# Causal attention of pairs of heads with the scores in the two halves of the TensorE array, and the high parts of the last 512 probabilities on GpSimd

### What is the reference?

```python
def attn(x, w_q, w_k, w_v, w_o):                 # x (8, 512, 128), w_q (16, 64, 128)
    q = jnp.einsum('ntc,hdc->nhtd', x, w_q)
    k = jnp.einsum('ntc,hdc->nhtd', x, w_k)
    v = jnp.einsum('ntc,hdc->nhtd', x, w_v)
    a = jnp.einsum('nhtd,nhsd->nhts', q, k) / jnp.sqrt(dk)
    a = jnp.where(mask, -jnp.inf, a)             # causal
    a = jax.nn.softmax(a, axis=-1)
    y = jnp.einsum('nhts,nhsd->nthd', a, v)
    return y.reshape(y.shape[0], y.shape[1], -1) @ w_o

x = x + _layernorm(attn(_layernorm(x), w_q, w_k, w_v, w_o))
x = x + _layernorm(two_layers(_layernorm(x), ...))   # local attention and feed-forward, unchanged
```

### What does the change do?

The queries and keys of two heads are now made by two products (`a_qk`), with the 64 rows of one head in partitions 0 to 63 and those of the other in 64 to 127; the multiplied matrix `mh` is gone. The scores contract over 64 rows: the products of the two heads are issued in turns, one on the upper and one on the lower half of the array, into two of four banks, so that a row block of a pair has two steps of buffers where a row block of a head had three. One VectorE instruction takes the maxima of both heads. ScalarE makes the high parts of the first 768 columns, and GpSimd those of the last 512 by a copy of its own, before its subtraction over all 1280. There are four buffers of `prob`; `parts` keeps two and `pt` three. The output of a head has one buffer in the first half of `wide`, and the `turned` list uses the second half. `a_norm` goes head by head. All four engine lists are rewritten in slots of one pair. Longer runs of removed lines are left out; they stand in the kernel above.

```diff
 SCORES = sum(SW)
+HIGH = SCORES - 512
...
+ASLOTS = range(-2, PAIRS_A + 5)
+
+
+def pair_at(p, k):
+
+    return [p + k] if 0 <= p + k < PAIRS_A else []
+
+
+def turned_v(p):
+
+    b, k = divmod(p + 2, PAIRS)
+    return [("v", b, 2 * (k % NT) + k // NT)] if 0 <= b < BATCH else []
+
+
+def turned_x(p):
+    b, s = divmod(p, PAIRS)
+    return [("x", b + 1)] if s == 1 and 0 <= b < BATCH - 1 else []
+
+
+def turned_y(p):
+    return [("y", q) for q in pair_at(p, -3)]
+
+
+def turned_back(p):
+    b, s = divmod(p, PAIRS)
+    return [("back", b - 1)] if s == 3 and 1 <= b <= BATCH else []
+
+
+TURNED = [("x", 0)] + [use for p in ASLOTS for use in turned_v(p) + turned_x(p) + turned_y(p) + turned_back(p)]
 TURN = {use: n for n, use in enumerate(TURNED)}
...
-        bank = [ctx.enter_context(nc.psum_tensor(f"bank{i}", [P, 512], F32)) for i in range(6)]
+        quad = ctx.enter_context(nc.psum_tensor("quad", [P, 2048], F32))
+        bank = [quad[:, 512 * i:512 * i + 512] for i in range(4)]
+        bank += [ctx.enter_context(nc.psum_tensor(f"bank{i}", [P, 512], F32))[:, :] for i in (4, 5)]
...
-        mh = [big[0][:, H * C * n:H * C * (n + 1)].rearrange("p (h c) -> p h c", h=H) for n in range(2)]
+        wqk = [[big[0][:, H * DK * (2 * a + n):H * DK * (2 * a + n + 1)] for n in range(2)] for a in range(2)]
...
-        zt = [mid[0][:, 1024 * n:1024 * n + 1024].rearrange("p (a t) -> p a t", a=2) for n in range(2)]
-        yt = [mid[1][:, T * n:T * n + T] for n in range(2)]
+        qkt = [[[mid[r][:, T * (2 * a + n):T * (2 * a + n + 1)] for n in range(2)] for a in range(2)] for r in range(2)]
...
+            yt = [sa(f"yt_{s}", [P, T], F32R) for s in ("hi", "lo")]
+            prob += [sa(f"prob{n}", [P, SCORES]) for n in (2, 3)]
+            negmax = sa("negmax", [P, 2, NT, 2])
...
             def a_first_norm(b):
                 a_root(n_step, 2 * NT * (b + 1), mv0, vare0, rstd0, n_rstd, b + 1)
+                if b:
+                    pool.wait_ge(t_ps, TURN[("x", b - 1)] + 1)
                 a_normed(lambda j: x1[:, NT * b + j, :], lambda j: xh[:, j, :], mv0, rstd0, xh_ready)
 
+            def a_high(g):
+
+                pool.wait_ge(s_exp, NT * (g // 2 + 1))
+                if g >= 2:
+                    pool.wait_ge(p_turned[(g - 2) % 3], 16 * ((g - 2) // 3 + 1))
+                pool.tensor_copy(parts[g % 2][:, HIGH:SCORES], prob[g % 4][:, HIGH:]).then_inc(p_rest, 1)
+
+            def a_low(g):
+                pool.wait_ge(p_hi, g + 1)
+                pool.wait_ge(p_rest, g + 1)
+                if g >= 2:
+                    pool.wait_ge(p_turned[(g - 2) % 3], 16 * ((g - 2) // 3 + 1))
+                pool.tensor_tensor(parts[g % 2][:, SCORES:], prob[g % 4][:, :], parts[g % 2][:, 0:SCORES],
+                                   ALU.subtract).then_inc(p_lo, 1)
+
             a_first_norm(0)
...
+            for p in ASLOTS:
+                for q in pair_at(p, -1):
+                    a_low(2 * q)
+                    a_high(2 * q + 1)
+                    a_low(2 * q + 1)
+                b, s = divmod(p, PAIRS)
+                if s == 4 and 1 <= b < BATCH:
+                    a_root(e_step, 4 * NT * b, mv, vare, rstd, e_rstd, 2 * b)
+                    a_normed(lambda j: x1[:, NT * (b - 1) + j, :], lambda j: xf[:, NT * (b - 1) + j, :], mv, rstd, e_norm)
+                b, s = divmod(p, PAIRS)
+                if s == PAIRS - 1 and b + 2 < BATCH:
+                    a_first_norm(b + 2)
+                for q in pair_at(p, 0):
+                    a_high(2 * q)
+                b, s = divmod(p, PAIRS)
+                if s == 3 and 1 <= b < BATCH:
                     here = slice(NT * (b - 1), NT * b)
                     a_root(e_step, 4 * NT * b - 2 * NT, mv, vare, rstd, e_rstd, 2 * b - 1)
                     a_normed(lambda j: bk[:, j, :], lambda j: xn[:, j, :], mv, rstd, e_norm)
                     pool.wait_ge(e_norm, 9 * b - 5)
                     pool.tensor_tensor(x1[:, here, :], x1[:, here, :], xn[:, :, :], ALU.add).then_inc(e_norm, 1)
-                if s == 9 and 1 <= b < BATCH:
-                    a_root(e_step, 4 * NT * b, mv, vare, rstd, e_rstd, 2 * b)
-                    a_normed(lambda j: x1[:, NT * (b - 1) + j, :], lambda j: xf[:, NT * (b - 1) + j, :],
-                             mv, rstd, e_norm)
...
-            def a_exp(g, j):
-                n = NT * g + j
+            def a_exp(q, j):
+                n = NT * q + j
                 act.wait_ge(s_max, n + 1)
-                if j == 0 and g >= 2:
-                    act.wait_ge(p_lo, g - 1)
-                act.activation(prob[g % 2][:, SO[j]:SO[j] + SW[j]], bank[n % 3][:, 0:SW[j]], ACT.Exp,
-                               bias=negmax[:, g % 2, j:j + 1]).then_inc(s_exp, 1)
+                if j == 0 and q >= 2:
+                    act.wait_ge(p_lo, 2 * q - 2)
+                for e in range(2):
+                    ex = act.activation(prob[(2 * q + e) % 4][:, SO[j]:SO[j] + SW[j]], bank[2 * (n % 2) + e][:, 0:SW[j]], ACT.Exp,
+                                        bias=negmax[:, q % 2, j, e:e + 1])
+                ex.then_inc(s_exp, 1)
 
             def a_high(g):
                 if g >= 2:
                     act.wait_ge(p_turned[(g - 2) % 3], 16 * ((g - 2) // 3 + 1))
...
+                act.wait_ge(s_exp, NT * (g // 2 + 1))
+                copy(parts[g % 2][:, 0:HIGH], prob[g % 4][:, 0:HIGH]).then_inc(p_hi, 1)
+
+            def a_qk(q, a):
+
+                act.wait_ge(z_ps, 2 * q + a + 1)
+                if q >= 2:
+                    act.wait_ge(s_ps, NT * (q - 1))
+                copy(qkt[q % 2][a][0], bank[5]).then_inc(z_hi, 1)
...
+
+            def a_tail(b):
+                act.wait_ge(a_ps, b + 1)
+                copy(tail[:, :], bank[4]).then_inc(a_sb, 1)
...
+            a_turned(("x", 0))
+            for p in ASLOTS:
+                for use in turned_v(p):
                     a_turned(use)
...
+                for q in pair_at(p, 1):
+                    a_qk(q, 0)
+                for q in pair_at(p, -1):
+                    a_high(2 * q)
+                for use in turned_x(p):
                     a_turned(use)
-                if 0 <= g - WEIGHTS_AT < 3:
-                    attention_weights(0, g - WEIGHTS_AT)
-                if g == HEADS_A + 1:
+                for q in pair_at(p, 0):
+                    a_exp(q, 1)
+                for q in pair_at(p, 1):
+                    a_qk(q, 1)
+                for q in pair_at(p, -1):
+                    a_high(2 * q + 1)
+                for use in turned_y(p):
+                    a_turned(use)
+                for use in turned_back(p):
+                    a_tail(use[1])
+                for q in pair_at(p, 0):
+                    a_exp(q, 2)
+                    a_exp(q, 3)
+                for q in pair_at(p, 1):
+                    a_exp(q, 0)
+                if 0 <= p - WEIGHTS_AT < 3:
+                    attention_weights(0, p - WEIGHTS_AT)
+                if p == PAIRS_A:
                     act.preload_act_table_set("natural_log_exp_and_others")
                     b_five(("x", 0))
-                if g == HEADS_A + 5:
+                if p == PAIRS_A + 3:
                     attention_weights(0, 3)
...
-            def a_max(g, j):
-                n = NT * g + j
+            def a_max(q, j):
+                n = NT * q + j
                 dve.wait_ge(s_ps, n + 1)
...
+                two = quad[:, 1024 * (n % 2):1024 * (n % 2) + 1024].rearrange("p (e n) -> p e n", e=2)
+                dve.tensor_reduce(negmax[:, q % 2, j, :], two[:, :, 0:SW[j]], AX.X, ALU.max, negate=True).then_inc(s_max, 1)
+
+            def a_qk(q, a):
+                dve.wait_ge(z_hi, 2 * q + a + 1)
+                low(qkt[q % 2][a][1], bank[5], qkt[q % 2][a][0]).then_inc(z_lo, 1)
+
+            def a_norm(g):
+                dve.wait_ge(y_ps, g + 1)
+                y = wide[:, 0:NT * VROW].rearrange("p (j n) -> p j n", j=NT)
+                dve.reciprocal(rinv[:, g % 2, :], y[:, :, DK]).then_inc(rinv_ready, 1)
+                dve.wait_ge(rinv_ready, g + 1)
+                dve.tensor_tensor(ysb[:, g // 2 % 2, :, g % 2, :], y[:, :, 0:DK],
+                                  rinv[:, g % 2, :, None].to_broadcast([P, NT, DK]), ALU.mult).then_inc(y_norm, 1)
 
...
+            for p in ASLOTS:
+                if p == PAIRS_A + 3:
                     b_rot_b(0)
                     b_rot_a(0)
                     column_ahead(1)
-                if g == HEADS_A + 6:
+                for q in pair_at(p, 0):
+                    a_max(q, 1)
+                for use in turned_v(p):
+                    a_turned(use)
+                for q in pair_at(p, 1):
+                    a_qk(q, 0)
+                for q in pair_at(p, -2):
+                    a_norm(2 * q)
+                for use in turned_x(p):
+                    a_turned(use)
+                for q in pair_at(p, 0):
+                    a_max(q, 2)
```

(152 more changed lines are left out.)

162 lines of the change are left out of this document (17 added, 145 removed).

### What does the profiler show before the change?

The page is one execution under the profiler, slowest core; times in us unless marked ns, Lnnn a source line. Parts: engine busy times, 40 slices in busy tenths (PEclk is TensorE's granted clock), DMA queues, the critical chain, the costliest instruction groups (busy, mean ns, idle before and its releaser), DMA issues.

```text
span 1665.2 us, 40333 instructions
## 1 busy us (share of the span) xinstructions
PE 1445.4 (87%) x15536; PEld 1146.6 (69%) x15536; DVE 1136.9 (68%) x2380; ACT 1132.6 (68%) x2301; POOL 1134.9 (68%) x1096
## 2 busy tenths in 40 slices
PE   4899898989898899987788889995978999999786
PEld 4677777767676777766577677774756777777565
DVE  2676666757666666775678778884747888888556
ACT  2787676767676676865466666674946777777577
POOL 1555656565655666564789888883757888888667
PEclk9999999999999999998899989997988999999888
DMA  6567575656567565755235344432003444444401
GB/s 161 101 122 121 103 127 100 124 105 118 111 113 127 96 127 99 140 103 104 42 64 112 72 79 78 78 75 51 14 1 62 75 76 79 78 80 83 76 14 51
DMA packets 502138, 147.56 MB, mean 89 GB/s; under 512 B 481554, under 2 KB 493372, under 8 KB 501948
## 3 DMA queue, kind: packets, MB, share of 16 engines
q1 hardware_dynamic: 498858, 144.20, 47.4%
q10 hardware_dynamic: 3090, 0.78, 0.2%
HBM read 8.40 MB, written 2.10 MB: 6 GB/s over the span
## 4 chain that ended last, share of the span: by engine, by line
POOL 37%; PE 28%; DMA 10%; ACT 9%; issue 8%; DVE 7%; SPq 1%; POOLq 0%; ACTq 0%; DVEq 0%
POOL parts L476 9%; PE bank L304 6%; DMA pt<-parts 6%; PE bank L306 5%; POOL lparts L523 5%; PE bank L305 5%; POOL work L541 5%; POOL work L559 3%; ACT parts L662 3%; DMA lpt<-lparts 3%; POOL work L529 2%; PE bank L1489 2%; POOL xh L461 2%; POOL rstd L456 1%; POOL xf L461 1%
## 5 line engine op out<-in xcount | busy, mean ns | idle before, releaser
L476 POOL TENSOR_TENSOR parts<-prob,parts 128x1280 f16<-128x1280 f32 x128 | 336.6, 2630 | 306.4 <-ACT parts L662 306.4
L685 ACT ACTIVATE prob<-bank,negmax 128x128 f32<-128x128 f32 (+3 forms) x512 | 254.1, 528 | 123.0 <-DVE negmax L981 75.5
L981 DVE TENSOR_REDUCE negmax<-bank 128x1 f32<-128x128 f32 (+3 forms) x512 | 234.9, 485 | 41.4 <-PE bank L1379 36.5
L662 ACT ACTIVATE mid<-bank 128x512 fp32r<-128x512 f32 x256 | 151.7, 597 | 129.6 <-PE bank L1537 78.9
L304 PE MATMUL bank<-xt_hi,mid 128*128 128x128 f32 (+3 forms) x512 | 199.7, 390 | 38.9 <-ACT prob L685 38.5
L976 DVE TENSOR_TENSOR mid<-bank,mid 128x512 fp32r<-128x512 f32 x256 | 176.1, 691 | 71.6 <-ACT mid L662 69.9
L1489 PEld LDWEIGHTS bank<-big 64*128 64x128 f32 x3072 | 178.7, 190 | 27.6 <-issue 27.6
L1489 PE MATMUL bank<-big 64*128 64x128 f32 x3072 | 187.8, 276 | 0.0
L662 ACT ACTIVATE parts<-prob 128x1280 f16<-128x1280 f32 x128 | 161.9, 1265 | 19.9 <-DMA pt<-parts 19.8
L305 PE MATMUL bank<-xt_lo,mid 128*128 128x128 f32 (+3 forms) x512 | 167.7, 328 | 0.0
L306 PE MATMUL bank<-xt_hi,mid 128*128 128x128 f32 (+3 forms) x512 | 167.3, 327 | 0.0
(11 more groups left out here) (210 smaller groups left out, 4090.9 us busy)
## 6 DMA issues: line engine op xcount, KB each, us to landing
vsh<-lva SPq DMA_DIRECT2D x112, 130.0 KB, 2.4
pt<-parts SPq DMA_TRANSPOSE x128, 4.9
lpt<-lparts SPq DMA_TRANSPOSE x128, 3.0
out<-xf SPq DMA_DIRECT2D x8, 256.0 KB, 2.3
stage<-in_L_ffn_wqkv SPq DMA_DIRECT2D x2, 768.0 KB
hs<-xf SPq DMA_DIRECT2D x10, 127.0 KB
hs<-xf ACTq DMA_DIRECT2D x6, 127.0 KB
stage<-in_L_ffn_w SPq DMA_DIRECT2D x2, 341.0 KB
```

The lines of the kernel that those rows point to most:

```text
L476: pool.tensor_tensor(parts[n][:, SCORES:], prob[n][:, :], parts[n][:, 0:SCORES], ALU.subtract).then_inc(p_lo, 1)
L662: return act.activation(dst, src, ACT.Copy)
L685: act.activation(prob[g % 2][:, SO[j]:SO[j] + SW[j]], bank[n % 3][:, 0:SW[j]], ACT.Exp, bias=negmax[:, g % 2, j:j + 1]).then_inc(s_exp, 1)
L981: dve.tensor_reduce(negmax[:, g % 2, j:j + 1], bank[n % 3][:, 0:SW[j]], AX.X, ALU.max, negate=True).then_inc(s_max, 1)
```

### How long did it take before?

| quantity | value |
| --- | --- |
| median of 3 runs | 1674.16 us (1669.43 to 1674.46) |
| profiled execution, its own time | 1666.96 us |
| its span | 1665.2 us |
| PE busy | 1445.4 us (87%) |
| PE weight loads busy | 1146.6 us (69%) |
| DVE busy | 1136.9 us (68%) |
| ACT busy | 1132.6 us (68%) |
| POOL busy | 1134.9 us (68%) |

### What was predicted before the run?

No engine alone bounds the first attention: PE takes 5.26 of 5.75 us a head, the `parts` loop 5.16. Going to 5.15 us saves 77 us over 128 heads, some 7 return: 1674 - 70 = 1604 us, range 1562 to 1668.

### What happened to the run time?

The edit saved 3.6% of the run time.

The changed kernel takes 1612.22 us (1611.28 to 1613.16 in 4 runs) against 1674.31 us before. The ratio is 0.9635, with a 95% interval of 0.9616 to 0.9655: 62 us less. The profiled executions have spans of 1611.0 and 1665.2 us.

A forecast was written before the change was run, and what follows sets the result against it.

The forecast's parts named there:

- Two heads' scores cost what one head's do: First attention, PE: both heads' 64-row products run at once, from 2.49 us for one head's scores, saving about 1.15 us a head.
- PE is busy for 4.1 us a head afterwards: First attention: PE's 5.26 us a head falls by about 1.15 us through the paired scores, leaving 4.1 us.
- GpSimd's copy costs 0.9 us: First attention: GpSimd's added 512-column copy, estimated from a 1.16 us subtraction of that size, brings GpSimd to 4.35 us a head.
- The loop through the two buffers of parts: First attention: high part, low part and transposing DMA over two buffers, (0.9 + 2.63 + 6.41)/2 = 4.97 us a head, becomes the limit.
- GpSimd leads that loop: First attention: after the change GpSimd, at 4.35 us a head, leads the 4.97 us loop through `parts`.
- ScalarE drops by 0.5 us a head: First attention: ScalarE copies 768 columns in place of 1280, about 0.5 us a head less.
- the first link of the loop: First attention: making the high part in `parts`, 1.28 us before, counted as 0.9 us after.
- Filling and draining in pairs: Start and end of the first attention's run of 128 heads: working in pairs gives back some 7 us.
- The opposite case: First attention: pairs with fewer buffers make engines wait for each other, 6.05 us a head, 1712 us; chance of slower 0.12.

### Why was the prediction right, and which of its terms were off?

The forecast was 1604 us with a range of 1562 to 1668 us; 1612.2 us was measured. The main cause of the 62 us is that the score products of two heads, each over 64 rows, run at the same time in the two halves of the array. With those same products kept from overlapping, by a full-array product between them, the kernel took 1738.0 us instead of 1612.2: PE was busy for 492.5 of 500 us, and a head took 6.06 us from 200 to 700 us, against 5.77 before the change and 5.24 after it. About 0.54 us a head of that run belongs to the passages between half and full array, an estimate from its timeline. Without them it would stand at 5.52 us, so the overlap carries at least 0.28 of the 0.53 us gained there. Up to 0.25 us may come from the rest of the order in pairs; that share stays open.

- *Two heads' scores cost what one head's do, 1.15 us a head less on PE.* Right in mechanism, a little large. A pair's scores took 3.08 us where two heads' took 4.98 us, 0.95 us less a head. What wasn't counted is 0.09 to 0.11 us more ahead of the masks in each of the four blocks of a pair, and 0.20 us in all for the second masks. The Trainium skill, "TensorEngine Tiling (Array Packing)", Key Properties, says that different tiles can load and multiply in parallel and that a change of the tiling mode drains the engine. The trace agrees with the first by six 64-row products of 512 columns in 0.89 us, where three full ones took 0.79; the 0.16 us from a mask to a 64-row product, where a full one followed after 0.04 us, fit the second.
- *PE is busy for 4.1 us a head afterwards.* It was 4.62 us (443.95/96), against 5.26 before: the busy time fell by 0.64 us where the scores fell by 0.95. What fills the difference stays open.
- *GpSimd's copy costs 0.9 us, and GpSimd 4.35 us a head.* The copy took 0.61 us and the engine 4.04 us. The subtraction of the same size, 1.16 us, was a poor measure of a copy.
- *The loop through the two buffers of parts, with a DMA of 6.41 us, becomes the limit, at 4.97 us and with waiting 5.15 us a head.* The pace was nearly met, 5.21 us, but partly by luck: the loop is shorter than that. The 6.41 us were a single DMA near the longest of its stage; from issue to landing the median was 4.9 us before and 5.3 us after. With ScalarE's 0.85 us beside the copy, 2.63 us and 5.3 us the loop comes to 4.39 us a head. In the kernel before it hardly held anything: ScalarE waited for the buffer's DMA 14 times in 87 heads, 14.2 us in all, while PE was busy for 457 of 500 us. And a third buffer for 99 heads gave only 12 us (1600.4 us): GpSimd's wait for the DMA shrank from 82 to 25 us, but its wait for ScalarE's copy grew from 19 to 68 us, and PE went on waiting for turned probabilities, 40 us in 500 against 38.
- *GpSimd leads that loop.* Borne out: 0.98 us less subtraction brought it from 5.19 to 4.88 us a head (1567.6 us). Nor is its load even: between 409 and 433 us, with two layer normalizations in its list, it was busy for 22.8 of 23.9 us, and a head took about 6 us. Its load alone isn't the whole, since 0.61 us less of it with 0.42 us more in ScalarE's copy gained nothing (1616.0 us).
- *ScalarE drops by 0.5 us a head, and the first link of the loop from 1.28 to 0.9 us.* ScalarE's busy time fell by 0.56 us, its copy from 1.27 to 0.85 us, but this is a small part of the gain. Put into the kernel before by itself, the division of the copy took 1659.4 us instead of 1674.1 us; taken out of the changed kernel it left 1616.0 us, which the intervals don't tell from 1612.2.
- *Filling and draining in pairs give back 7 us.* Mis-sized: the first transposing DMA started 6.9 us later, and from the last one to the end it took 7.1 us more, 14 us in the profiled executions. In the part at the start the clock has a share that wasn't measured apart: the slower level, 1.2 GHz, lasted until 48 us, where it had ended by 39 us in the kernel before (lines below).
- *The opposite case, a pace of 6.05 us because the engines wait for each other,* didn't come. By the estimate above, the rest of the order in pairs lies between no gain and 0.25 us a head.

### What carries over to other kernels?

When a product contracts over 64 rows, put two of them into the two halves of the array and keep them together: here three pairs of products took 0.89 us and three full ones 0.79, and every full-array product set between them cost a passage each way. Price such a relief at what the next limit lets through: 0.95 us of TensorE's work a head became 0.54 us of pace, since the way over GpSimd and the DMA was next. Take the length of a link that varies, as a DMA's, from the median of many and not from one case in the timeline. A wait for a buffer at the head of that way shows where a queue forms, and not what a further buffer will give, as the wait may only move on; test it by shortening the work in the way as well.

### What did the runs show of the hardware that was not expected?

The order in which the 64-row products of the two halves were listed made no difference: three of one head before three of the other gave 1613.4 us against 1612.2, and they began in pairs all the same. The Trainium skill, "TensorE: Matmul & The Clock Gate", Step-by-step: what each phase is for, describes a queue of 64 entries that pulls weight loads ahead while products stay in program order; how that leads from such a list to products in pairs no run here shows.

At the start the slower clock level lasts longer in the kernel after. These are the first two stretches of the kernel before, and then of the one after: length, busy us with the number of instructions for PE, PEld, DVE, ACT and POOL, granted clock, DMA share and GB/s.

```profile
0.00:20.00 20.00, 9.10 (x40) 8.47 (x40) 3.98 (x6) 6.94 (x11) 0.30 (x5) 1.00 0.97 232
20.00:48.00 28.00, 17.08 (x68) 12.78 (x69) 12.86 (x32) 10.08 (x19) 8.30 (x11) 1.00 0.28 74
```

```profile
0.00:20.00 20.00, 4.53 (x24) 4.05 (x24) 5.69 (x12) 6.71 (x11) 1.26 (x9) 0.85 0.96 251
20.00:48.00 28.00, 17.49 (x59) 10.53 (x60) 9.32 (x24) 6.97 (x14) 9.13 (x13) 0.56 0.21 60
```

The 1.00 given for the kernel before can't hold for all of its second stretch, as its products show. Each pair of rows has one of the last products at the slower level and one of the first at the faster, first before and then after:

```profile
36.30 0.63 PE L306 MATMUL bank<-xt_hi,big 128*128 128x512 f32 x1
...
39.70 0.40 PE L306 MATMUL bank<-xt_hi,mid 128*128 128x512 f32 x1
```

```profile
44.87 0.63 PE L312 MATMUL bank<-xt_hi,big 128*128 128x512 f32 x1
45.43 1.65 PE L1421 MATMUL quad<-mid 64*128 64x512 f32 x6
47.01 0.40 PE L1424 MATMUL quad<-causal,ident 128*128 128x128 bf16 x2
...
48.16 0.39 PE L312 MATMUL bank<-xt_hi,big 128*128 128x512 f32 x1
```

A product of 512 columns takes 0.63 us at the slower level and 0.40 us at the faster, and a 512-column block of the first pair 1.58 us to its mask against 0.89 us later. So a granted clock of 1.00 in the first 39 us isn't to be trusted without the durations beside it. PE was busy for 9.10 of the first 20 us before and for 4.53 after, since the product of the query and key weights is gone; both kernels ran slow products at 30 us all the same.

The kernel with a full-array product between the halves stayed at a granted clock of 0.50 from 20 to 108 us, although PE was busy for 76.5 of these 88 us, and had 1.00 from 200 to 700 us. What kept it low for so long no run here shows.
